# Up-projection accumulated in PSUM on the transposed x3, with y as one pass

### What does this kernel compute?

```python
x = x + x @ W0[id] + b0[id]                    # L0: gives x1
x = x + pooled(softmax(mask(score(x))), x)     # L1: gives x2
x = x + x @ W2[id].T + b2[id]                  # L2: gives x3
z = relu(x @ Wd[id] + bd[id])                  # L3: down-projection, 128 wide
y = x + z @ Wu[id] + bu[id]                    # up-projection and residual
x = x + (y - mean(y)) * rsqrt(var(y) + 1e-5) * g[id] + b[id]
```

### What was edited?

The transposes of x3 now open an accumulation group in `ps_x3`, the up-projection adds to it in place, and y is a single pass over the 128x512 bank that adds bu. The pass that made x3+bu goes. In PSUM the up-projection must now wait until ScalarE has copied the transposed x3 out (it is still needed for the output residual). In the loop the up-projection moves behind `transpose_probs`. In the tail, batch 7 takes the same form.

```diff
-        ps_up = [ps_du[:, 0:SEQ], ps_x3[:, 0:SEQ]]
-        ps_up_last = [ps_du[:, 0:SEQ], ps_l0[:, 0:SEQ]]
+        ps_up = [ps_x3[:, 0:DIM], ps_x3[:, DIM:2 * DIM]]
...
             def load_w3(X, early=False):
...
-                    sp.wait_ge(y_ready, upto(b - 2, TB))
+                    sp.wait_ge(y_ready, upto(b - 2))
...
             def x3_to_tm(X):
...
-                        mm = nc.tensor.transpose(ps_x3[:, s * DIM + k * P:s * DIM + (k + 1) * P],
-                                                 x3_fm[p][:, k, s * P:(s + 1) * P], ident[:, :])
+                        mm = nc.tensor.matmul(ps_x3[:, s * DIM + k * P:s * DIM + (k + 1) * P],
+                                              x3_fm[p][:, k, s * P:(s + 1) * P], ident[:, :], is_transpose=True,
+                                              start=(k == 0 and s == 0), stop=False, skip_group_check=True)
                 mm.then_inc(x3t_done, 1)
 
-            def adapter_up(X, banks=ps_up):
+            def adapter_up(X, copied=True):
 
                 b, p, n = X
                 pe.wait_ge(z_ready, upto(b))
+                if copied:
+                    pe.wait_ge(x3tm_ready, upto(b))
                 for s in range(TB):
-                    if s == 1 and banks is ps_up:
-                        pe.wait_ge(x3tm_ready, upto(b))
-                    nc.tensor.matmul(banks[s], z_fm[p][:, s * P:(s + 1) * P], w3_sb[p][:, CH * BOT:CH * BOT + DIM],
-                                     start=True, stop=True).then_inc(up_done, 1)
+                    mm = nc.tensor.matmul(ps_up[s], z_fm[p][:, s * P:(s + 1) * P], w3_sb[p][:, CH * BOT:CH * BOT + DIM],
+                                          start=False, stop=True, skip_group_check=True)
+                mm.then_inc(up_done, 1)
...
                 adapter_down(C)
                 x3_to_tm(C)
                 x1_to_tm(A)
+                transpose_probs(B)
                 adapter_up(C)
-                transpose_probs(B)
                 score_layer(A)
                 pool_half(B, 0)
-                pe.wait_ge(y_ready, upto(C[0], TB))
+                pe.wait_ge(y_ready, upto(C[0]))
                 pool_half(B, 1)
...
-            adapter_up(t7, ps_up_last)
+            adapter_up(t7, copied=False)
...
-            def up_residual(X):
-
-                b, p, n = X
-                dve.wait_ge(rows_in[p], (n + 1) * 16)
-                dve.wait_ge(x3tm_ready, upto(b))
-                nc.vector.tensor_tensor(x3bu[p][:, :, :], x3_tm[p][:, :, :], row_of(rows_sb[p], BU), ALU.add).then_inc(x3bu_ready, 1)
-
-            def y_block(X, s, banks=ps_up):
-
-                b, p, n = X
-                if s == 0:
-                    dve.wait_ge(x3bu_ready, upto(b))
-                dve.wait_ge(up_done, TB * b + s + 1)
-                nc.vector.tensor_tensor(y_tm[p][:, s, :], banks[s], x3bu[p][:, s, :], ALU.add).then_inc(y_ready, 1)
+            def y_blocks(X, table, loaded, count):
+
+                b, p, n = X
+                dve.wait_ge(loaded, count)
+                dve.wait_ge(up_done, upto(b))
+                nc.vector.tensor_tensor(y_tm[p][:, :, :], ps_x3[:, :].rearrange("p (s d) -> p s d", s=TB), row_of(table, BU),
+                                        ALU.add).then_inc(y_ready, 1)
...
                 normalise(B)
                 if D:
                     y_shift(D)
-                up_residual(C)
-                y_block(C, 0)
-                y_block(C, 1)
+                y_blocks(C, rows_sb[C[1]], rows_in[C[1]], (C[2] + 1) * 16)
                 y_stats(C, 0)
                 y_stats(C, 1)
                 score_bias(A)
...
-            dve.wait_ge(rows_last_in, 16)
-            dve.wait_ge(x3t_done, upto(b))
-            nc.vector.tensor_tensor(x3bu[p][:, :, :], ps_x3[:, :].rearrange("p (s d) -> p s d", s=TB), row_of(rows_last, BU),
-                                    ALU.add).then_inc(x3bu_ready, 1)
             y_shift(t6)
-            y_block(t7, 0, ps_up_last)
-            y_block(t7, 1, ps_up_last)
+            y_blocks(t7, rows_last, rows_last_in, 16)
```

More of the change, by code:

```diff
@@ L123, in build @@
         x3_tm = pair("x3_tm", [P, TB, DIM])
-        x3bu = pair("x3bu", [P, TB, DIM])
         x3b = pair("x3b", [P, TB, DIM])
@@ L209, in build @@
         y_ready = sem("y_ready")
-        x3bu_ready = sem("x3bu_ready")
         stats_ready = sem("stats_ready")
@@ L547, in _ @@
             adapter_down(t7)
-            pe.wait_ge(y_ready, upto(t6[0], TB))
+            pe.wait_ge(y_ready, upto(t6[0]))
             x3_to_tm(t7)
-            adapter_up(t7, ps_up_last)
+            adapter_up(t7, copied=False)
             b, p, n = t7
@@ L662, in x3_half @@
                                                x2_fm[p][:, m, :], ALU.add, ALU.add).then_inc(x3fm_ready, 1)
-            def up_residual(X):
+            def y_blocks(X, table, loaded, count):
                 b, p, n = X
-                dve.wait_ge(rows_in[p], (n + 1) * 16)
-                dve.wait_ge(x3tm_ready, upto(b))
-                nc.vector.tensor_tensor(x3bu[p][:, :, :], x3_tm[p][:, :, :], row_of(rows_sb[p], BU), ALU.add).then_inc(x3bu_ready, 1)
-            def y_block(X, s, banks=ps_up):
-                b, p, n = X
-                if s == 0:
-                    dve.wait_ge(x3bu_ready, upto(b))
-                dve.wait_ge(up_done, TB * b + s + 1)
-                nc.vector.tensor_tensor(y_tm[p][:, s, :], banks[s], x3bu[p][:, s, :], ALU.add).then_inc(y_ready, 1)
+                dve.wait_ge(loaded, count)
+                dve.wait_ge(up_done, upto(b))
+                nc.vector.tensor_tensor(y_tm[p][:, :, :], ps_x3[:, :].rearrange("p (s d) -> p s d", s=TB), row_of(table, BU),
+                                        ALU.add).then_inc(y_ready, 1)
             def y_stats(X, s):
                 b, p, n = X
-                dve.wait_ge(y_ready, TB * b + s + 1)
+                dve.wait_ge(y_ready, upto(b))
                 nc.vector.bn_stats(stats[p][:, s, :], y_tm[p][:, s, :]).then_inc(stats_ready, 1)
@@ L790, in _ @@
             x2_half(t7, 1, ps_pool_last)
-            up_residual(t6)
-            y_block(t6, 0)
-            y_block(t6, 1)
+            y_blocks(t6, rows_sb[t6[1]], rows_in[t6[1]], (t6[2] + 1) * 16)
             x3_half(t7, 0)
```

### What did one profiled run look like?

One profiled execution on the slowest core, in us unless ns is written; L12 is line 12 of the kernel. 1 busy time (PEld: TensorE's weight loads), 2 busy tenths in 40 slices (PEclk: granted clock), 3 DMA queues, 4 the chain that ended last, 5 costly groups with the idle time before them and its releaser, 6 DMA issues.

```text
span 101.8 us, 1998 instructions
## 1 busy us (share of the span) xinstructions
PE 85.2 (84%) x468; PEld 69.9 (69%) x468; DVE 79.3 (78%) x317; ACT 37.5 (37%) x111; POOL 36.9 (36%) x58
## 2 busy tenths in 40 slices
PE   4939929999999999989996999899879747986940
PEld 3627629986877889878875898787668624864620
DVE  0003745449799999999999999999999899498980
ACT  0500342304531456247504763455346523901400
POOL 7220010000240030773193309713921392288570
PEclk9999995569999999999999999999999999999998
DMA  2583443352623764088606850884356018602014
GB/s 47 119 302 100 103 103 103 103 181 77 170 59 94 221 226 121 0 232 267 184 19 238 245 168 12 282 255 125 92 177 195 0 77 241 177 21 110 0 52 155
DMA packets 7642, 13.88 MB, mean 136 GB/s; under 512 B 1106, under 2 KB 1746, under 8 KB 7634
## 3 DMA queue, kind: packets, MB, share of 16 engines
q1 hardware_dynamic: 6048, 11.56, 37.7%
q10 hardware_dynamic: 1586, 2.23, 7.0%
HBM read 11.69 MB, written 2.10 MB: 135 GB/s over the span
## 4 chain that ended last, share of the span: by engine, by line
DVE 38%; PE 33%; SPq 10%; issue 9%; DMA 3%; POOL 2%; ACT 1%; POOLq 1%; DVEq 1%
SPq L286 8%; DVE x_fm L653 6%; PE ps_du L459 5%; PE ps_t L402 5%; DVE x3bu L669 4%; DVE dkey L603 4%; PE ps_pl L437 4%; PE ps_l L383 3%; DVE x_fm L661 3%; DVE nmasked L609 3%; PE ps_x L393 3%; DMA w_third<-w_dram 3%; DVE y_tm L677 2%; DVE nbmax_o L600 2%; PE ps_x L469 2%
## 5 line engine op out<-in xcount | busy, mean ns | idle before, releaser
L1010 POOL TENSOR_TENSOR scaled<-n_tm,rows_sb 128x512 f32<-128x512 f32 x6 | 7.6, 1271 | 19.9 <-ACT n_tm L894 19.9
L383 PE MATMUL ps_l<-x_fm,w_sb 128*128 128x256 f32 x44 | 11.4, 383 | 1.8 <-DMA w_sb<-w_dram 1.7
L459 PE MATMUL ps_du<-x_fm,w_sb 128*128 128x256 f32 x32 | 9.1, 404 | 4.2 <-DVE x_fm L661 4.2
L568 DVE SCALAR_TENSOR_TENSOR x_fm<-ps_l,w_sb,x_fm 128x256 f32<-128x256 f32 x11 | 5.2, 475 | 8.3 <-PE ps_l L383 8.3
L997 POOL TENSOR_TENSOR rstd<-veps,half_neg 128x2 f32<-128x2 f32 x8 | 5.8, 724 | 15.6 <-DVE veps L695 15.5
L991 POOL COPY mask_b<-masks 128x132 f32 x8 | 2.4, 296 | 21.9 <-DVE nmax L609 18.3
L383 PEld LDWEIGHTS ps_l<-x_fm,w_sb 128*128 128x128 f32 x44 | 7.9, 190 | 3.5 <-issue 2.7
L448 PE MATMUL ps_pl<-x_fm,w_sb 128*128 128x256 f32 x32 | 9.7, 386 | 0.1
L1004 POOL TENSOR_TENSOR x3b<-x_tm,rows_sb 128x512 f32<-128x512 f32 x7 | 8.9, 1272 | 2.0 <-ACT x_tm L887 2.0
L448 PE MATMUL ps_x<-x_fm,w_sb 128*128 128x256 f32 x32 | 9.5, 379 | 0.0
L459 PEld LDWEIGHTS ps_du<-x_fm,w_sb 128*128 128x128 f32 x32 | 5.2, 188 | 5.8 <-issue 3.4
(11 more groups left out here) (111 smaller groups left out, 206.0 us busy)
## 6 DMA issues: line engine op xcount, KB each, us to landing
w_sb<-w_dram SPq DMA_DIRECT2D x15, 257.0 KB, 3.1
rows_sb<-rows_dram SPq DMA_DIRECT2D x7, 384.0 KB, 3.7
w_sb<-w_dram SPq DMA_DIRECT2D x8, 256.5 KB, 3.0
x_fm<-xT_dram ACTq DMA_DIRECT2D x7, 256.0 KB, 3.4
out_dram<-out_tm SPq DMA_DIRECT2D x6, 256.0 KB, 3.3
out_dram<-out_tm SPq DMA_DIRECT2D x4, 128.0 KB, 1.8
rows_last<-rows_dram SPq DMA_DIRECT2D x1, 384.0 KB, 4.6
w_third<-w_dram SPq DMA_DIRECT2D x1, 257.0 KB, 2.6
```

The lines of the kernel that those rows point to most:

```text
L383: mm = nc.tensor.matmul(banks[m], w0b[:, k * DIM + m * P:k * DIM + (m + 1) * P], x0[:, k, :], start=(k == 0), stop=(k == CH - 1))
L459: mm = nc.tensor.matmul(down, w3_sb[p][:, k * BOT:(k + 1) * BOT], x3_fm[p][:, k, :], start=(k == 0), stop=(k == CH - 1))
L1010: nc.gpsimd.tensor_tensor(scaled[p][:, :, :], n_tm[p][:, :, :], row_of(rows_sb[p], G), ALU.mult).then_inc(scaled_ready, 1)
```

### What were the times without the change?

| what | value |
| --- | --- |
| median of three runs | 102.54 us (102.04 to 103.14) |
| span of the profiled execution, first to last instruction | 101.8 us |
| TensorE (PE) matmul, busy | 85.2 us, 84% |
| VectorE (DVE), busy | 79.3 us, 78% |
| ScalarE (ACT), busy | 37.5 us, 37% |
| GpSimd (POOL), busy | 36.9 us, 36% |
| chain that ended last, largest shares | DVE 38%, PE 33%, SyncE's queue 10% |
| x3+bu, line 669, 7 passes | 7.2 us, mean 1030 ns |
| y, line 677, 16 passes | 414 to 425 ns each |

### Faster or slower?

The edit cost 2.2% of the run time.

The changed kernel takes 103.92 us (median of four, 103.48 to 105.11) against 102.61 us before: ratio 1.0222, 95% interval 1.0156 to 1.0287. In a second set of runs the ratio was 1.0185, 1.0119 to 1.025. It is slower; whether by 2% or more, the intervals leave open. Some executions ran in a slower state with a lower granted clock (here the one of 105.11 us), and the ratios are those of the others.

What follows compares the result with a forecast made beforehand. It took TensorE and VectorE to set the loop's end in turns, both arriving together where the change acts. The sum 102.5 + 1.5 - 0.8 - 0.9 = 102.3, a little more for the transposes, gave 102.5 us, range 101.2 to 103.8.

Steps and rivals of the forecast that it cites:

- filled a wait: In the loop, x3+bu ran while TensorE was still busy with the up-projection, so removing it there gains nothing.
- the new pass: The single y pass on VectorE has the form of the last batch's PSUM pass and takes 0.69 us.
- a late y delays everything behind it: VectorE works in program order, so what delays y delays x2 and everything behind it.
- the way that it named: In the loop, late y delays the statistics to 68.2 us, and x2 follows 1.03 later, at 69.2 instead of 68.94.
- gains at the two ends: First adapter step about 0.8 us less; in the tail x3+bu goes, about 0.9 us kept after waiting for l2 matmuls.
- the term of the loop: y waits for both up-projection blocks, now behind the transposed probs: about 0.3 us lost per step, 1.5 over five steps.
- a little more: Allowance for transposes that may now wait for the normalised probs, taking the sum from 102.3 to 102.5 us.
- its way to slower: TensorE waits some 0.2 us for normalised probs in each of five steps: 103.6 us; chance of slower 0.30.

### Why was the prediction wrong?

The forecast was 102.5 us, no change, with a range up to 103.8; the change came out at 103.92 us, ratio 1.0222 (1.0156 to 1.0287).

**The main cause.** In the fused form y needs the whole up-projection, and the up-projection has two gates at nearly the same time. One is ScalarE's copy of the transposed x3 out of the bank that is about to be accumulated into: it ends about 2.7 us after the start of x3. The other is the transposes of the probs with their wait for the normalised probs: the up-projection behind them begins about 3.0 us after x3. So in the step from batch 4 to batch 5 y's statistics start 4.88 us after x3 instead of 4.32, all that VectorE does behind y follows later, and each of the five loop steps takes 0.54 to 0.62 us longer, 2.85 in all. A square of four kernels shows it, in the time from the first batch's x3 to the seventh's (59.53 us before the change): both gates, the change as made, 61.86 us; the copy alone, with the up-projection moved back ahead of the probs, 61.77; the probs alone, with the copy reading a constant tile so that nothing waits for it, 61.73; neither, 59.12. Taking away one gate gives 0.1 us in all, taking away both 2.74. Of the 2.74, 2.30 lie in the five loop steps, so the two gates account for most of the 2.85 us lost there; the other 0.44 lie in the first adapter step.

**What held.** The prediction said that x3+bu in the loop filled a wait and its removal would win nothing there. With that pass put back, the stretch took 61.84 us, as without it, and the idle time ahead of y fell from 1.30 to 0.55 us. It said that the new pass would take 0.69 us: it took 0.69. It said that VectorE works in program order and that a late y delays everything behind it: that held, though not along the way that it named. It put gains at the two ends, 0.8 us in the first adapter step and 0.9 in the tail: they were 0.5 and, with the granted clock at 1.00 there, 0.8. The first was smaller because y came 1.35 us after the end of the copy (25.72 to 27.07 us), where the prediction had allowed 1.1 for the up-projection.

**The step that failed** is the term of the loop: "about 0.3 us lost per step, 1.5 us over five steps". It measured 0.57 us a step, 2.85 over five. The sum took the old end of the up-projection and added 0.44 us for the two pairs of transposes, which puts y at 3.91 us after x3; y started at 4.16. Most of the gap is the wait for the normalised probs: the transposes held TensorE from 65.15 to 65.80 us, 0.65 us instead of 0.44. The prediction allowed 0.2 us in all for this wait ("a little more") and named the wait in every step, 0.2 us each, as its way to slower, with 103.6 us (its own terms add to 102.5 + 1.0 = 103.5). That should have been the likeliest case: the trace before showed the normalised probs ready at 66.28 us (65.68 + 0.60), while the second pair, moved up to where the up-projection had started at 65.95, would have reached them at about 66.17. ScalarE's copy stands nowhere in the sum. Behind the probs that cost nothing, but the copy is why moving the up-projection back gives only 0.09 us.

The path was wrong too. The prediction let y delay x2, and x2 the rest of the step. x2 came only 0.39 us later after x3, the step 0.57. The score pass, which also stands behind y on VectorE, came 0.57 later, and through tanh and the normalisation on ScalarE it starts GpSimd's passes. While these run, VectorE's small passes ahead of the next x3 are held: dkey, 0.16 us in other steps, took 1.25 there and ended with GpSimd's pass, at 72.65 against 72.63 us. This hold was there before the change (1.21 us in the same step), and in all five steps of both kernels x3 starts 0.06 to 0.07 us ahead of the end of a GpSimd pass. With the up-projection moved back, x2 came 0.11 us later in that step than in the changed kernel, the score pass 0.08 earlier, and the step was 0.08 us shorter: it follows the score pass, not x2. No run took GpSimd's passes away, so what the step would take without them stays open.

With the measured terms the prediction's sum is 102.5 + 2.85 - 0.5 - 0.8 = 104.05 us, against 103.92. That they agree so well is partly luck, since executions of one kernel lie more than 1 us apart.

The order of the transposes and the up-projection on TensorE was not the cause by itself either. With the old two-bank y and only the order changed, the stretch took 60.05 us, 0.52 us over before, and the ratio was 1.0039 (0.9936 to 1.0142).

### What carries over to other kernels?

A pass removed from a busy engine is worth only what the engine did not spend waiting at that place: ask what the next pass will wait for once the removed one is gone. Accumulating into a bank that another engine must first copy out puts that copy ahead of the matmul; if a second reordering hides that wait, it becomes a gate of its own, and undoing one of the two shows almost nothing. Test such pairs as a square of four kernels, and read them over a stretch of the trace in which the granted clock is the same. And follow a delay to the engine that sets the end of the step: here it ran through ScalarE and GpSimd back to VectorE, and the pass that looked next in line, x2, had time to spare.

### What did the hardware show unexpectedly?

Where a stretch of TensorE near the lower clock level fell changed from execution to execution: at 15 to 23 us in the profile before (granted 0.50 in 17.5 to 20 us, after TensorE had waited 1.94 us for a weight load), in 84 to 92 us in the second profile of the changed kernel (0.78 and 0.80). There the time from batch 6's x3 to the end was 17.95 us instead of 16.6. Of the six profiles of kernels with the single y pass, four have this slow stretch: over the 8 us after batch 6's x3 the granted clock reads 0.79, and the time to the end is 17.55 to 17.95 us. The other two read 1.00 and take 16.6 and 16.7. The two profiles with the old y passes read 1.00 and take 17.3 and 17.4. So in these four executions the tail's gain is gone; whether the change makes the slow stretch likelier is not shown. In the first profile of the changed kernel the granted clock reads 1.00 for 7 to 13 us, but the first four L0 matmuls took 2.05 us at 7.26, after a wait of 2.03 us for a load, against 1.10 us before: the granted column does not show every slow stretch.

x3+bu took 1.81 us in the first adapter step of the kernel before, where GpSimd's x3b pass had begun 0.02 us earlier (27.74 to 29.02 us): the rest, 29.02 to 29.57, is 0.55 us, not more than the 0.69 to 0.76 that the pass took in the loop. In the tail it took 1.71 us, from 89.39 to 91.10, beside a GpSimd pass from 89.28 to 90.55, which again leaves 0.55. y from PSUM took 0.69 us in all eight passes, also at 90.02 us beside a GpSimd pass that ran from 89.66 to 90.93.
